# A fused conv stack on one core: how the sums of its first block are turned back, and when its first matrix products run

**Profile.** One profiled execution on the slowest core, in us unless ns is written; L12 is line 12 of the kernel. 1 busy time (PEld: TensorE's weight loads), 2 busy tenths in 40 slices (PEclk: granted clock), 3 DMA queues, 4 the chain that ended last, 5 costly groups with the idle time before them and its releaser, 6 DMA issues.

```text
span 392.3 us, 13682 instructions
## 1 busy us (share of the span) xinstructions
PE 371.4 (95%) x6245; PEld 299.9 (76%) x6245; DVE 256.6 (65%) x375; ACT 78.0 (20%) x132; POOL 123.7 (32%) x257
## 2 busy tenths in 40 slices
PE   5889999999999999999999999999899979799994
PEld 4448999999999999999999999723266652267672
DVE  5692788879778788788797888654234075932252
ACT  1741002002020020020200000180624038752200
POOL 3697715838877040040130000115002019500001
PEclk9999999999999999999999999899999998999999
DMA  7903000000000000000000000089400000013014
GB/s 239 222 4 93 2 3 3 2 2 3 3 2 4 2 2 3 2 2 3 3 2 3 2 3 2 0 185 209 100 0 2 3 1 2 0 44 74 3 69 151
DMA packets 8234, 14.24 MB, mean 36 GB/s; under 512 B 2608, under 2 KB 3120, under 8 KB 8176
## 3 DMA queue, kind: packets, MB, share of 16 engines
q1 hardware_dynamic: 7024, 11.51, 11.5%
q10 hardware_dynamic: 1152, 1.86, 1.7%
HBM read 6.13 MB, written 2.10 MB: 21 GB/s over the span
## 4 chain that ended last, share of the span: by engine, by line
PE 86%; DVE 9%; DMA 2%; issue 1%; ACT 1%; POOL 0%; POOLq 0%; SPq 0%; DVEq 0%; ACTq 0%
PE ps L860 54%; PE ps L915 7%; PE ps L1040 5%; PE ps L1065 5%; PE ps L902 4%; PE ps L985 3%; PE ps L1009 2%; DVE WLO L1108 2%; DMA X<-in_x 2%; PE ps L1025 1%; PE ps L880 1%; PE ps L975 1%; DVE UB L1094 1%; DVE ST L1289 1%; PE ps L928 1%
## 5 line engine op out<-in xcount | busy, mean ns | idle before, releaser
L860 PE MATMUL ps<-WHI,LO 32*128 32x512 f32 x1152 | 211.5, 389 | 0.0
L860 PE MATMUL ps<-WLO,HI 32*128 32x512 f32 x1152 | 209.7, 393 | 0.0
L860 PE MATMUL ps<-WHI,HI 32*128 32x512 f32 x1152 | 205.6, 391 | 0.0
L860 PEld LDWEIGHTS ps<-WHI,LO 32*128 32x128 f32 x1152 | 167.8, 183 | 1.2
L860 PEld LDWEIGHTS ps<-WHI,HI 32*128 32x128 f32 x1152 | 160.6, 183 | 1.5 <-issue 0.2
L860 PEld LDWEIGHTS ps<-WLO,HI 32*128 32x128 f32 x1152 | 156.7, 183 | 0.6
L1128 DVE TENSOR_TENSOR PROD<-ps,PT 128x512 f32<-128x512 f32 x128 | 88.1, 688 | 43.3 <-PE ps L860 43.1
L1136 DVE TENSOR_REDUCE RED<-PROD 128x64 f32<-128x1024 f32 x64 | 78.1, 1220 | 2.2
L491 POOL TENSOR_TENSOR LO<-UB,HI 128x630 fp32r<-128x630 f32 (+1 forms) x24 | 37.8, 1604 | 81.5 <-ACT HI L667 79.2
L667 ACT ACTIVATE HI<-UB 128x630 fp32r<-128x630 f32 (+1 forms) x24 | 15.7, 722 | 161.0 <-PE ps L860 152.8
L880 PE MATMUL ps<-ID,RED 32*128 32x32 f32 x248 | 43.8, 256 | 0.0
(11 more groups left out here) (223 smaller groups left out, 344.3 us busy)
## 6 DMA issues: line engine op xcount, KB each, us to landing
SK<-IMG SPq DMA_DIRECT2D x24, 131.8 KB, 3.2
RA<-in_w SPq DMA_DIRECT2D x12, 192.0 KB, 5.4
out_x<-OT SPq DMA_DIRECT2D x8, 256.0 KB, 2.2
YQ<-IMG SPq DMA_DIRECT2D x16, 66.0 KB, 2.4
X<-in_x SPq DMA_DIRECT2D x4, 256.0 KB, 5.1
X<-in_x ACTq DMA_DIRECT2D x4, 256.0 KB, 5.5
SK<-IMG ACTq DMA_DIRECT2D x12, 65.8 KB, 3.9
W2A<-in_w2a SPq DMA_DIRECT2D x4, 144.0 KB, 2.9
```

What stands on the lines that cost most here:

```text
L860: ins = pe.matmul(ps[n % P_BANKS][:, :], strip_pixels(m, b, g, tap), wt[32 * b:32 * b + 32, tap, :], start=(i == 0), stop=(i == PROD_TAPS ...
```

**Old kernel.**

- median of three runs: 392.92 us
- the profiled execution's own time: 394.12 us
- its span in the trace: 392.3 us
- busy: PE, PEld: 371.4 us (95%), 299.9 us (76%)
- busy: DVE, ACT, POOL: 256.6 us (65%), 78.0 us (20%), 123.7 us (32%)
- product matmuls (line 860): 3456, three groups of 1152, all of 32 rows and 512 columns
- identity matmuls of `back_part` (line 880): 248
- VectorE's multiplications (line 1128) and sums (line 1136): 128 and 64

**Task.**

```python
def _L0_conv_ref(x, W, pw, pb, cw, cb):
    B, C, H, Wd = x.shape
    P = H * Wd
    ...
    para = jax.nn.relu(_conv2d(x, pw, pb, 0))          # 32 -> 16 channels, 1x1
    para = _conv2d(para, cw, cb, 1)                    # 16 -> 16 channels, 3x3
    para = para.reshape(B, BASES, P)
    xu = jax.lax.conv_general_dilated_patches(x, filter_shape=(K, K), window_strides=(1, 1), padding=[(PAD, PAD), (PAD, PAD)])
    xu = xu.reshape(B, g, J, P)                        # J = 32 channels x 9 taps
    Wb = W.reshape(g, Og, J, BASES)
    t = jnp.einsum('goje,bgjp->bgoep', Wb, xu)         # 32 outputs x 16 experts for every pixel
    out = jnp.einsum('bgoep,bep->bgop', t, para)       # weighted sum over the 16 experts
    return out.reshape(B, C, H, Wd)
...
x = x + _L0_conv_ref(_gn(x), ...)
x = x + _L1_conv_ref(_gn(x), ...)     # the second block normalizes the whole of the first one's result
```

**Change tried.**

**Turning back.** Three engines do it instead of TensorE. RED becomes a ring of 8 steps. After a strip VectorE turns its four steps at once in blocks of 32x32 (`turn_blocks`, one instruction of 128x512) into TURN. That leaves the blocks in the wrong places: ScalarE moves them with 16 small copies of 32 partitions x 128 (`move_blocks`) into SUMS, and GpSimd adds SUMS to X (`add_sums`). VectorE takes the statistics two strips later (`stats`). Only the last strip still goes through TensorE: three whole transposes (`back`) right after the product, which ScalarE copies to LAST, GpSimd adds and VectorE takes statistics of; and then the fourth, whose 128 pixels VectorE adds itself. The last chunk's statistics are so in three pieces.

**15 early steps.** The slots 0 to 14 of the product run in the head, 9 between the 1x1 and the 3x3 conv (where three fillers were) and 6 between the 3x3 conv and the transposes (where one was). The first tile's taps are taken in another order (FIRST_ORDER), so that these slots do without WLO. The banks 4 to 7 hold the first four tiles, so the transposes of para go to the banks 0 to 3. VectorE takes all four edge rows, ScalarE rounds the second third of the weights before it empties the 1x1 conv and the last third and HI of strip 1 after it, and GpSimd forms LO of strip 1 only after VectorE has made all of WLO.

**Distances.** In the steps 0 and 1 the four row groups run in the same slot. From slot 54 on they are 0, 3, 10 and 13 slots behind: 877 slots in all.

```diff
-SKEW = 7
+SKEW = (0, 3, 10, 13)
...
-T_SLOT = 2 * PROD_TAPS + 8
+FIRST_A, FIRST_B = 9, 15
+FIRST_ORDER = tuple(range(6)) + tuple(range(9, 15)) + tuple(range(6, 9)) + tuple(range(15, 27))
+RING = 8
...
+            def add_sums(k):
+
+                gp.wait_ge(blocks_moved, k + 1)
+                xs = X[:, k * CH:(k + 1) * CH]
+                gp.tensor_tensor(xs, xs, SUMS[k % 2][:, :], ALU.add).then_inc(x1_done, 1)
...
             lo(0)
+            gp.wait_ge(w0_lo, 3)
             lo(1)
...
             lo(3)
+            add_sums(0)
...
+            gp.wait_ge(last_copied, 1)
+            k = NCH - 1
+            for r, m in ((0, 4), (4, 2)):
+                xs, ls = last_rows(X[:, k * CH:(k + 1) * CH], r, m), last_rows(LAST[:, :], r, m)
+                gp.tensor_tensor(xs, xs, ls, ALU.add).then_inc(last_added, 1)
             rstd(2)
...
             hi(0)
-            hi(1)
             weights_hi(0)
+            weights_hi(1)
...
             for b in range(2):
                 act.activation(pq_rows(b, 0, 8), pq_bank(b), ACT.Relu, bias=PAR[:, PB:PB + 1]).then_inc(pq_by_scalar, 1)
-            for b in range(2):
-                act.activation(pq_rows(b, 8, 1), pq_edge_bank(b), ACT.Relu, bias=PB8[:, 0:1]).then_inc(pq_by_scalar, 1)
...
-            weights_hi(1)
             weights_hi(2)
+            hi(1)
...
+            def move_blocks(k):
+
+                act.wait_ge(blocks_turned, k + 1)
+                if k >= 2:
+                    act.wait_ge(x1_done, k - 1)
+                for i in range(4):
+                    for b in range(B):
+                        to = SUMS[k % 2][32 * b:32 * b + 32, :].rearrange("p (h d r c) -> p h d r c", h=2, d=2, r=2)[:, :, i // 2, :, i % 2 * 32:i % 2 * 32 + 32]
+                        ins = act.activation(to, TURN[k % 2][32 * i:32 * i + 32, :, b, :].rearrange("p (h r) c -> p h r c", h=2), ACT.Copy)
+                ins.then_inc(blocks_moved, 1)
 
             for s in range(2, NCH):
                 hi(s)
+                move_blocks(s - 2)
...
+                if first:
+                    pe.wait_ge(pq_by_vector, b + 1)
+                elif g == 1 and i == 0 and b % 2 == 0:
+                    pe.wait_ge(pt_by_vector, b // 2 + 1)
...
+            def block0(first, end):
+
+                for slot in range(first, end):
+                    for b in range(B):
+                        q = slot if slot < 2 * PROD_TAPS else max(slot - SKEW[b], 2 * PROD_TAPS)
+                        if slot >= 2 * PROD_TAPS and slot - SKEW[b] < 2 * PROD_TAPS:
+                            continue
+                        g, i = divmod(q, PROD_TAPS)
+                        if g < NT:
+                            product_tap(g, b, FIRST_ORDER[i] if g == 0 else i)
...
-            fill_x(3)
+            block0(0, FIRST_A)
...
-            fill_x(1)
+            block0(FIRST_A, FIRST_B)
...
-            def block0():
-
-                for slot in range(PROD_TAPS * NT + SKEW * (B - 1)):
-                    for b in range(B):
-                        g, s = divmod(slot - 2 * b - T_SLOT, PROD_TAPS)
-                        if s == 0 and 0 <= g < NT - 1:
-                            back_part(g, b)
...
-            block0()
+            block0(FIRST_B, PROD_TAPS * NT + SKEW[B - 1])
             pe.wait_ge(mix_ready, 1)
             pe.wait_ge(product_done, B * NT - 4)
-            fill(4, 2)
-            back(NT - 1)
-            fill(10, 2)
+            pe.wait_ge(sum_done, 2 * NT - 2)
+            for g in range(NT - STRIP_T, NT - 1):
+                back(g)
+            fill(4, 4)
+            pe.wait_ge(sum_done, 2 * NT)
+            back(NT - 1, True)
+            fill(10, 4)
...
-            def finish_chunk(k):
-
-                ve.wait_ge(sums_transposed, STRIP_T * k + STRIP_T)
-                xs = X[:, k * CH:(k + 1) * CH]
-                ve.tensor_tensor(xs, sums_bank(k % 2), xs, ALU.add).then_inc(x1_done, 1)
+            def turn_blocks(k):
+
+                ve.wait_ge(sum_done, 2 * STRIP_T * (k + 1))
+                if k >= 2:
+                    ve.wait_ge(blocks_moved, k - 1)
+                t = k * STRIP_T % RING
+                ve.transpose(TURN[k % 2][:, :, :, :].rearrange("p t b c -> p (t b c)"),
+                             RED[:, t:t + STRIP_T, :].rearrange("p t n -> p (t n)")).then_inc(blocks_turned, 1)
...
-                    elif b == 2 and g > 0 and g % STRIP_T == 0:
-                        finish_chunk(g // STRIP_T - 1)
-            finish_chunk(NCH - 1)
+                    elif b == 2 and g >= STRIP_T and g % STRIP_T == 0:
+                        turn_blocks(g // STRIP_T - 1)
+                    elif b == 0 and g >= 3 * STRIP_T and g % STRIP_T == 0:
+                        stats(g // STRIP_T - 3)
+            stats(NCH - 3)
+            stats(NCH - 2)
```

More of the change, by code:

```diff
@@ L165, in build @@
         PROD = [sb(f"PROD{i}", [P, 2 * CH])[0] for i in range(2)]
-        RED = [sb(f"RED{i}", [P, P])[0] for i in range(2)]
+        RED = sb("RED", [P, RING, P])[0]
+        LAST = sb("LAST", [P, CH])[0]
+        TURN = [sb(f"TURN{i}", [P, STRIP_T, B, C])[0] for i in range(2)]
+        SUMS = [sb(f"SUMS{i}", [P, CH])[0] for i in range(2)]
         assert cursor[0] <= nc.sbuf_usable_end, (cursor[0], nc.sbuf_usable_end)
@@ L793, in _, with product_tap, back @@
         def _(pe):
+            def product_tap(g, b, i):
+                n, tap = B * g + b, i % TAPS
+                first = g == 0 and i == 0
+                if first:
+                    pe.wait_ge(pq_by_vector, b + 1)
+                elif g == 1 and i == 0 and b % 2 == 0:
+                    pe.wait_ge(pt_by_vector, b // 2 + 1)
+                elif g == 1 and i == 0:
+                    pe.wait_ge(pt_by_scalar, b // 2 + 1)
+                elif i == 0:
+                    pe.wait_ge(product_done, n - P_BANKS + 1 if n >= B + P_BANKS else n - 2 * B + 1)
+                if b == 0 and g % STRIP_T == 0:
+                    if i == 0:
+                        pe.wait_ge(hi_done, 3 * (g // STRIP_T + 1))
+                    elif i == TAPS:
+                        pe.wait_ge(lo_done, 3 * (g // STRIP_T + 1))
+                if n == 0 and tap % 3 == 0:
+                    if i < TAPS:
+                        pe.wait_ge(w0_hi, tap // 3 + 1)
+                    elif i >= 2 * TAPS:
+                        pe.wait_ge(w0_lo, tap // 3 + 1)
+                m, wt = ((HI, WHI), (LO, WHI), (HI, WLO))[i // TAPS]
+                ins = pe.matmul(product_bank(n), strip_pixels(m, b, g, tap), wt[32 * b:32 * b + 32, tap, :],
+                                start=(i == 0), stop=(i == PROD_TAPS - 1))
+                if i == PROD_TAPS - 1:
+                    ins.then_inc(tile_done, 1)
+            def back(g, last=False):
+                t = g % STRIP_T
+                r = t // 2 * 4 + t % 2
+                pe.transpose(sums_bank(0 if last else 1).rearrange("p (r c) -> p r c", c=W)[:, r:r + 3:2, :], RED[:, g % RING, :], ID[:, :]).then_inc(sums_transposed, 1)
+            def block0(first, end):
[7 more added lines that the diff above has]
+                            product_tap(g, b, FIRST_ORDER[i] if g == 0 else i)
             def fill_x(n):
@@ L865, in sums_rows @@
-            def sums_rows(g):
-                t = g % STRIP_T
-                r = t // 2 * 4 + t % 2
-                return sums_bank(g // STRIP_T % 2).rearrange("p (r c) -> p r c", c=W)[:, r:r + 3:2, :]
-            def back_part(g, part):
-                if part == 0:
-                    pe.wait_ge(sum_done, 2 * g + 2)
-                    if g % STRIP_T == 0 and g >= 2 * STRIP_T:
-                        pe.wait_ge(x1_done, g // STRIP_T - 1)
-                else:
-                    pe.wait_ge(part_transposed, 3 * g + part)
-                p = slice(32 * part, 32 * part + 32)
-                ins = pe.matmul(sums_rows(g)[:, part // 2, part % 2 * 32:part % 2 * 32 + 32], RED[g % 2][p, :], ID[p, p], start=True, stop=True)
-                ins.then_inc(sums_transposed if part == 3 else part_transposed, 1)
@@ L1096, in _ @@
             ve.wait_ge(pw_edge_done, 1)
-            for b in (3, 2):
+            for b in range(B):
                 ve.tensor_scalar(pq_rows(b, 8, 1), pq_edge_bank(b), PB8[:, 0:1], 0.0, ALU.add, ALU.max).then_inc(pq_by_vector, 1)
@@ L1150, in _ @@
                         reduce(g, b // 2)
[L1151 to L1154 removed]
+                    elif b == 2 and g >= STRIP_T and g % STRIP_T == 0:
[4 more added lines that the diff above has]
+            stats(NCH - 2)
+            k = NCH - 1
+            last = X[:, k * CH:(k + 1) * CH]
+            ve.wait_ge(last_added, 2)
+            for i, (r, m) in enumerate(((0, 4), (4, 2))):
+                ve.bn_stats(ST[:, k + i, :], last_rows(last, r, m)).then_inc(stats1_done, 1)
+            ve.wait_ge(sums_transposed, STRIP_T)
+            xs = last_rows(last, 5, 2)
+            ve.tensor_tensor(xs, last_rows(sums_bank(0), 5, 2), xs, ALU.add).then_inc(x1_done, 1)
```

(3 more changed lines are left out.)

80 lines of the change are left out of this document (33 added, 47 removed).

**Predicted.** The prediction took TensorE's row of product instructions as the bound. Terms -15.4 - 1.8 - 3.4 + 0.3 + 0.2 = -20.1 us, from a median of 392.92, gave 372.8 us, range 370.5 to 376.5.

**Effect.** Run time went down by 4.8%.

The changed kernel takes 373.69 us (median of 4 runs, 372.33 to 374.43) against 392.6 us (4 runs) for the kernel before on the same chip; the ratio is 0.9522, with a 95% interval of 0.9474 to 0.9569, which is 16.9 to 20.7 us. The prediction was 372.8 us, with a range of 370.5 to 376.5. The profiled execution has a span of 371.8 us, 20.5 less than before. A second profile of the same kernel has 372.1 us, and on its chip the ratio is 0.9564 (0.9524 to 0.9603).

A forecast was written before the change was run, and what follows sets the result against it.

The forecast's parts named there:

- Slot of 226.7 ns, step of 6.12 us: Product on TensorE: each row group's own pace is 226.7 ns a slot, 6.11 to 6.12 us per 27-slot step.
- Rival C: Product: identity matmuls ran in gaps nobody gets back, so a slot stays at 244.8 ns; 387.6 us, chance 0.04.
- rival B: Product: the slot itself gets shorter than 226.7 ns; 364.2 us if 10 ns go, chance 0.03.
- Identity matmuls, -15.4 us: Product on TensorE: all 31 groups of turning back leave, 0.50 us a step, saving 15.4 us.
- Distances, -1.8 us: Product: row groups at 0/3/10/13 make 877 slots instead of 885, saving 1.8 us.
- Early slots, -3.4 + 0.3 us: Head: 15 product slots run early, saving 3.4 us, while slot 15 stands 0.3 us later than slot 0 did.
- WLO at no cost: Head, VectorE: WLO ends by 27.55 us and delays nothing, taken as 0; at worst +1.4 us.
- VectorE keeps up: Product: VectorE's four steps, statistics and a turning t of 0.7 us fit a 24.5 us strip; t may reach 1.8 us.
- Rivals D and E: VectorE becomes the bound: turning of 1.8 to 4.7 us, 373 to 392 us (0.05); above 4.7 us, slower (0.02).
- The end at 0: From the product's end to the second block: no net change, bounds -0.7 and +1.5 us.
- rival A: After the product: the clock falls where it didn't, or the end stretches; 374.5 to 376.5 us, chance 0.12.
- F, the second third of the weights is late: Head: early slots and conv wait for weights or LO; a DMA 2 us later gives 374.8 us, chance 0.05.

**Why the prediction was right.**

- **Slot of 226.7 ns, step of 6.12 us.** Right: 6.120 at every step from step 1 on. It rested on one step of the old trace and on the lone row group at the end. Rival C (the pace doesn't hold) and rival B (it gets faster) are out.
- **Identity matmuls, -15.4 us.** The size was right, since it was read as a difference of step lengths; 14.6 us came back when they did, without any use of them. What the 0.50 us of a group consist of the prediction didn't say, and my theory of it in the experiments, work in each row group, was wrong: 0.28 us stay on two banks, and 0.19 come from the parts following each other on one bank.
- **Distances, -1.8 us:** 1.83.
- **Early slots, -3.4 + 0.3 us:** the product starts 0.55 us later than before and has 3.4 us less to do; against the same kernel without them they gain 2.44 us. The 0.9 us by which the 3x3 conv was to slip is mostly not theirs: it slips to 21.03 without them, by ScalarE's new order, and to 21.20 with them.
- **WLO at no cost:** right (5.01 us, over at 25.4), with a reason that held only in part: with GpSimd's wait taken out, WLO stays as short.
- **VectorE keeps up:** right; t = 0.70 us against the 0.7 taken. The slack is 2.1 and not 1.8 us; VectorE's instructions back to back stand closer (0.60 for a multiplication, 1.14 for a sum) than the durations that I summed. GpSimd's additions leave it alone: the turning at 111.39 us, beside an addition that starts at 111.73, takes 0.70 us like the six others. Rivals D and E are out.
- **The end at 0:** it gave 0.46 us, inside the bounds. The clock did not fall there; rival A had looked for the reverse.
- **F, the second third of the weights is late:** it was the mark that everything behind hung on, ScalarE waited 1.52 us for its DMA, but it landed when expected.

The sum of the terms was 20.1 us, the spans differ by 20.5, the medians by 18.9 (392.6 to 373.69), which is within what a median of four runs can tell here. That the median came within 0.9 us of the forecast is partly luck: the same kernel's runs go from 372.3 to 376.8 us with the clock's falls, for which the sum has no term. The evidence for the mechanism is the table of stretches, not this agreement.

**What to carry to other kernels.**

When an engine is the bound, price what is to be taken out of its row by the difference between a stretch with it and one without, not by the instructions' durations: 248 instructions of 256 ns were worth 15 us, not 63. Small matmuls that pass one bank from row group to row group can cost more than their work: a second bank, with waits twice as far apart, gave back 5.8 of the 14.6 us here, a cheap thing to try before you move the work to other engines, which gave all of it. And compare stretches of a trace, not whole times, when the effect is below 1%: a clock that falls once more in a part that nobody touched is worth more than that.

**What the runs showed of the hardware that I had not expected.**

- A row group that gets four identity matmuls (32 x 128 loaded, 32 columns, two instructions each) holds up the whole row of instructions by 0.245 us for each; one in each of four row groups, on two banks, costs 0.28 us together.
- VectorE's 32x32 turning of 128x512 float32 takes 0.70 us, 0.60 from one to the next: no dearer than the other passes over 512 elements, such as the statistics at 0.69.
- A matmul of 32 rows and 512 columns follows its predecessor in the same row group after 226.7 ns, one of 480 after 216.7.
- GpSimd's LO and VectorE's WLO, both with two inputs from SBUF, hold each other up. In the kernel before, they alternate: LO operations start at 19.52, 20.80 and 23.82 us and end at 20.83, 23.87 and 26.88, WLO's start at 19.86, 22.37 and 25.41 and end at 22.45, 25.48 and 28.50. Each one that starts inside another of the other engine ends 1.4 to 1.6 us behind that one's end, about its own time alone (1.3 to 1.6 for LO, 1.7 for WLO), so both engines lose. In the run without GpSimd's wait only GpSimd loses: an LO that starts at 23.20, inside a WLO that ends at 23.84, isn't done before 26.70, while the next WLO, which starts at 23.76, takes its usual 1.74 us. The Trainium skill ("SBUF — State Buffer", section "Who interferes with whom") says that these two share ports under an exclusive lock and that the order of issue decides who is blocked. All five overlaps of the kernel before agree with it, and so does the start of this LO; but then a WLO that started after the LO went ahead of it, which that rule alone doesn't give.
